# Three edits round a fused attention loop: accumulators copied by ScalarE, maxima split by GpSimd, row-max tiles placed by VectorE's other work

**Trace summary.** One profiled execution on the slowest core, in us unless ns is written; L12 is line 12 of the kernel. 1 busy time (PEld: TensorE's weight loads), 2 busy tenths in 40 slices (PEclk: granted clock), 3 DMA queues, 4 the chain that ended last, 5 costly groups with the idle time before them and its releaser, 6 DMA issues.

```text
span 2395.2 us, 33358 instructions
## 1 busy us (share of the span) xinstructions
PE 2180.2 (91%) x11786; PEld 831.7 (35%) x11786; DVE 1814.2 (76%) x3544; ACT 1189.7 (50%) x1309; POOL 230.2 (10%) x276
## 2 busy tenths in 40 slices
PE   4868999999988999999997889679999999999898
PEld 2532333333333333333332345422333333332455
DVE  6469888888777888888888656578989898894321
ACT  2313555655434666666653342125666666668111
POOL 2330014102221000000000002110000000000100
PEclk8978999999899999999999899878999999999899
DMA  7874031312003204004013003225004022000100
GB/s 207 191 249 72 2 51 23 56 18 45 21 21 65 47 2 71 2 1 72 2 54 57 24 18 91 81 79 72 2 2 72 2 31 43 2 2 1 40 18 18
DMA packets 96971, 115.33 MB, mean 48 GB/s; under 512 B 11871, under 2 KB 80370, under 8 KB 96434
## 3 DMA queue, kind: packets, MB, share of 16 engines
q1 hardware_dynamic: 95730, 110.37, 21.9%
q0 software_dynamic: 1088, 2.89, 0.5%
HBM read 70.43 MB, written 43.06 MB: 47 GB/s over the span
## 4 chain that ended last, share of the span: by engine, by line
PE 60%; DVE 9%; issue 2%; ACT 1%; POOL 0%; DMA 0%; SPq 0%; POOLq 0%; DVEq 0%; ACTq 0%
PE ps L1336 17%; PE ps L1314 15%; PE ps L1368 14%; DVE mxb L1764 4%; PE ps L1490 4%; PE ps L1247 3%; PE ps L1499 2%; PE ps L1433 1%; PE ps L1254 1%; PE ps L1237 1%; PE ps L1346 1%; PE ps L1248 1%; DVE z L1678 1%; DVE st L1667 1%; ACT arena L1033 0%
## 5 line engine op out<-in xcount | busy, mean ns | idle before, releaser
L1033 ACT ACTIVATE arena<-ps 128x1024 f32<-128x1024 f32 (+4 forms) x1152 | 1077.4, 985 | 760.5 <-PE ps L1368 759.4
L1764 DVE TENSOR_REDUCE mxb<-ps 128x1 f32<-128x512 f32 (+4 forms) x2304 | 1350.5, 644 | 132.9 <-PE ps L1314 114.6
L1314 PE MATMUL ps<-arena 96*128 96x512 bf16 (+2 forms) x2688 | 787.2, 349 | 82.5 <-DVE mxb L1764 58.2
L1368 PE MATMUL ps<-arena 99*128 99x512 bf16 (+3 forms) x2304 | 655.4, 374 | 6.2 <-DMA arena<-scr_m 5.7
L1336 PE MATMUL ps<-arena 128*32 128x512 f32 (+4 forms) x4608 | 602.2, 595 | 3.5 <-ACT arena L1033 1.9
L1314 PEld LDWEIGHTS ps<-arena 96*128 96x128 bf16 x2688 | 216.9, 98 | 708.0 <-issue 596.9
L1368 PEld LDWEIGHTS ps<-arena 99*128 99x128 bf16 (+1 forms) x2304 | 214.8, 99 | 235.7 <-ACT arena L1033 32.1
L1336 PEld LDWEIGHTS ps<-arena 128*32 128x32 f32 (+1 forms) x4608 | 91.4, 108 | 195.6 <-issue 174.0
L809 POOL TENSOR_TENSOR rs<-ve,mhalf 128x4 f32<-128x4 f32 (+1 forms) x34 | 35.1, 1034 | 872.0 <-DVE ve L1673 719.2
L895 POOL TENSOR_SCALAR_AFFINE_SELECT arena<-arena 128x256 f32<-128x256 f32 x128 | 51.8, 412 | 374.3 <-ACT arena L1033 373.3
L1490 PE MATMUL ps<-xT,arena 128*128 128x512 f32 x192 | 84.8, 602 | 1.2 <-ACT xT L974 1.2
(11 more groups left out here) (230 smaller groups left out, 1304.7 us busy)
## 6 DMA issues: line engine op xcount, KB each, us to landing
arena<-scr_k SPq DMA_DIRECT2D x72, 256.0 KB, 8.3
arena<-scr_q SPq DMA_DIRECT2D x60, 256.0 KB, 12.5
scr_v<-arena SPq DMA_DIRECT2D x12, 1024.0 KB, 5.7
arena<-scr_v SPq DMA_DIRECT2D x12, 1024.0 KB, 17.4
scr_k<-arena SPq DMA_DIRECT2D x36, 256.0 KB, 3.2
scr_q<-arena SPq DMA_DIRECT2D x36, 256.0 KB, 2.3
arena<-scr_q SPq DMA_DIRECT2D x48, 64.0 KB, 2.4
scr_m<-mparts SPq DMA_DIRECT2D x144, 4.0 KB, 1.4
```

The lines of the kernel that those rows point to most:

```text
L1033: act.activation(probs[2 * (s % 2) + pair][0:kn, :, c0:CH], ps[0:kn, 2 * pair:2 * pair + 2, c0:CH], ACT.Exp, scale=scales[plan.units[u][0] ...
L1314: mm = pe.matmul(ps[:, b, at:at + n], sq[0:QROWS, j, q0:q0 + P], sk[0:QROWS, j, kb * CH:kb * CH + n], start=True, stop=not masked)
L1368: mm = pe.matmul(ps[0:kn, j, c0:CH], sk[0:QROWS + 3, j, kt * P:kt * P + kn], sq[0:QROWS + 3, j, qc * CH + c0:qc * CH + CH], start=True, st ...
L1764: dve.tensor_reduce(dst, ps[:, b, 0:nj * n].rearrange("p (j n) -> p j n", j=nj), AX.X, ALU.max).then_inc(ring_free, 1)
```

**Old kernel.**

| | before |
|---|---|
| median of 3 runs | 2391.54 us (2390.18 to 2396.34) |
| profiled execution: time, span | 2397.26 us, 2395.2 us |
| mean granted TensorE clock | 0.952 |
| busy: TensorE, VectorE, ScalarE, GpSimd | 91%, 76%, 50%, 10% |
| TensorE without work, 320 to 800 us (causal half of run 1) | 38.2 us |
| 800 to 1240 us (context half of run 1) | 8.9 us |
| 1240 to 1400 us (end of run 1, with B2 pieces) | 23.9 us |
| accumulator copy L1792 on VectorE | 48 x 687 ns, 33.0 us in all |
| four splitting operations L1781 to L1784, medians | 215, 280, 214, 280 ns, 48 times each |

**Computes.**

```python
scores = jnp.einsum('bhqd,bhkd->bhqk', Q, K)
if masked:
    scores = jnp.where(causal, -jnp.inf, scores)
att = softmax(scores / sqrt(sk))      # exp(x - row maximum) / sum
out = jnp.einsum('bhqk,bhkd->bhqd', att, V)
```

**Modification.** Three edits. The accumulator's copy goes from VectorE (`take_acc` between slots 1 and 2 of a unit's first step) to ScalarE, after the two exponentials of that step. VectorE keeps the negation of the maxima (L1779), which empties the bank, and the four splitting operations go to GpSimd. And the plan is laid out twice: the second time every step's length, by which the tiles are dealt out, is shortened by the VectorE time in nanoseconds (`WORK`) of the other pieces that the first layout put into it, with 50 ns as the least. The plan's order of the other pieces is made by the same code as before.

```diff
+WORK = {"last_max": 200, "turn_max": 320, "turn_acc": 640, "B1_o": 620, "B1_wo": 1950, "B1_norm": 1350, "B1_x": 620, "B1_q": 1500,
+        "B2_o": 620, "B2_wo": 1950, "B2_norm1": 1350, "B2_h": 620, "B2_wf": 1950, "B2_norm2": 3100, "B2_norm3": 750}
...
+        self.work = [0.0] * (len(self.steps) + 1)
+        self.lay(run)
+        self.work = [sum(WORK.get(i[0], 0) for slot in w for i in slot) for w in self.where]
+        self.lay(run)
...
+    def lay(self, run):
...
-        for _, _, c0, _, _ in self.steps:
-            self.at.append(self.at[-1] + 8 * (CH - c0) / 2.4 + 240)
+        for s, (_, _, c0, _, _) in enumerate(self.steps):
+            self.at.append(self.at[-1] + max(50.0, 8 * (CH - c0) / 2.4 + 240 - self.work[s]))
...
+            def split_max(run, u):          # on GpSimd
+
+                step, n = sem(f"max_step_{run}"), START + 3 * u
+                empty(pool, PLANS[run].ring, ("turn_max", u))
+                pool.wait_ge(sem(f"max_out_{run}"), START + u * 48)
+                pool.tensor_copy(mparts[:, 0, :], mneg[:, :]).then_inc(step, 1)
+                pool.wait_ge(step, n + 1)
+                pool.tensor_tensor(mres[:, :], mneg[:, :], mparts[:, 0, :], ALU.subtract).then_inc(step, 1)
+                pool.wait_ge(step, n + 2)
+                pool.tensor_copy(mparts[:, 1, :], mres[:, :]).then_inc(step, 1)
+                pool.wait_ge(step, n + 3)
+                pool.tensor_tensor(mparts[:, 2, :], mres[:, :], mparts[:, 1, :], ALU.subtract)\
+                    .then_inc(sem(f"max_split_{run}"), 1)
...
+                def take_acc(u):            # on ScalarE
+                    act.wait_ge(sem(f"pv_{run}"), START + (plan.start[1:] + [len(plan.steps)])[u])
+                    if u > 1:
+                        full(act, plan.ring, ("turn_acc", u - 2))
+                    act.activation(accS[:, u % 2, :], ps[:, ACC, :], ACT.Copy).then_inc(sem(f"acc_out_{run}"), 1)
...
+                    if kt == 0 and u > 0:
+                        take_acc(u - 1)
+                take_acc(len(plan.units) - 1)
...
                     b = full(dve, ring, ("turn_max", u))
-                    dve.wait_ge(sem(f"max_out_{run}"), START + u * 48)
                     dve.wait_ge(sem(f"max_split_{run}"), START + u)
                     dve.tensor_scalar(mneg[:, :], ps[0:QT, b, 0:P], -1.0, None, ALU.mult).then_inc(ring_free, 1)
-                    empty(dve, ring, ("turn_max", u))
-                    link(dve.tensor_copy(mparts[:, 0, :], mneg[:, :]))
-                    link(dve.tensor_tensor(mres[:, :], mneg[:, :], mparts[:, 0, :], ALU.subtract))
-                    link(dve.tensor_copy(mparts[:, 1, :], mres[:, :]))
-                    dve.tensor_tensor(mparts[:, 2, :], mres[:, :], mparts[:, 1, :], ALU.subtract)\
-                       .then_inc(sem(f"max_split_{run}"), 1)
-
-                ends = plan.start[1:] + [len(plan.steps)]
-
-                def take_acc(u):
-
-                    dve.wait_ge(sem(f"pv_{run}"), START + ends[u])
-                    dve.tensor_copy(accS[:, u % 2, :], ps[:, ACC, :]).then_inc(sem(f"acc_out_{run}"), 1)
...
-                    if kt == 0 and u > 0:
-                        take_acc(u - 1)
...
-                take_acc(len(plan.units) - 1)
```

More of the change, by code:

```diff
@@ L143, in __init__ @@
             self.steps += [(u, *t) for t in steps_of(a, qc)]
+        self.work = [0.0] * (len(self.steps) + 1)
+        self.lay(run)
+        self.work = [sum(WORK.get(i[0], 0) for slot in w for i in slot) for w in self.where]
+        self.lay(run)
+        self.tail = [("turn_acc", len(self.units) - 1)]
+        self.order = self.head + [i for w in self.where for slot in w for i in slot] + self.tail
+        self.ring = Ring(str(run), [i for i in self.order if i[0] not in self.NO_ENTRY], (), (4, 5, 6))
+    def lay(self, run):
         n = len(self.steps)
@@ L197, in __init__ @@
         self.sp.sort(key=lambda e: e[0])
-        self.tail = [("turn_acc", len(self.units) - 1)]
-        self.order = self.head + [i for w in self.where for slot in w for i in slot] + self.tail
-        self.ring = Ring(str(run), [i for i in self.order if i[0] not in self.NO_ENTRY], (), (4, 5, 6))
     def first_tiles(self, u):
@@ L325 @@
     "scalar": ["proj_t", "part_mid", "tanh_done", "gates_out", "silu_sh", "silu_moe", "silu_3", "q3_hi", "q3_mid", "ring_act_M"]
-    + [f"xT_{p}" for p in PASSES] + [f"exp_{r}" for r in RUNS],
+    + [f"xT_{p}" for p in PASSES] + [f"{n}_{r}" for n in ("exp", "acc_out") for r in RUNS],
     "vector": ["part_hi", "part_rest", "v_staged", "ln_var", "gate_in", "gate_diff", "onehot", "picked", "rows_new",
@@ L329 @@
                "q2_hi", "expert_at", "masked", "added_0", "added_1", "down_done", "up_done", "fw_ready", "ring_free_M"]
-    + [f"{n}_{r}" for n in ("ring_free", "mx_ready", "max_split", "acc_out", "normed") for r in RUNS],
+    + [f"{n}_{r}" for n in ("ring_free", "mx_ready", "normed") for r in RUNS],
     "gpsimd": ["consts", "staging", "part_lo", "ln_rstd", "ctx_pad", "res_B1", "causal_cut", "q2_mid", "q2_lo", "q3_lo", "bias_step", "bias_made", "o_taken_O3_0",
-               "o_taken_O3_1", "ones_made"],
+               "o_taken_O3_1", "ones_made"] + [f"{n}_{r}" for n in ("max_step", "max_split") for r in RUNS],
     "sync": [*(f"x_in_{t}" for t in range(NC)), "index_in", "bias_in", "weights_in", "weights_c", "later_in",
@@ L896, in cut_future @@
                                        pattern=[[0, 2], [1, P]], channel_multiplier=-1).then_inc(sem("causal_cut"), 1)
+            for item in plan.head:
+                if item[0] == "turn_max":
+                    split_max(1, item[1])
             for s in range(len(plan.steps)):
@@ L907, in _ @@
                         split_q2(item[1])
+                    elif item[0] == "turn_max":
+                        split_max(1, item[1])
                     else:
@@ L954, in _ @@
                     ask_rstd(item)
+            for item in PLANS[2].order:
+                if item[0] == "turn_max":
+                    split_max(2, item[1])
             pool.wait_ge(sem("normed_2"), START + 1)
@@ L1776, in split_max @@
                     b = full(dve, ring, ("turn_max", u))
-                    dve.wait_ge(sem(f"max_out_{run}"), START + u * 48)
                     dve.wait_ge(sem(f"max_split_{run}"), START + u)
                     dve.tensor_scalar(mneg[:, :], ps[0:QT, b, 0:P], -1.0, None, ALU.mult).then_inc(ring_free, 1)
-                    empty(dve, ring, ("turn_max", u))
-                    link(dve.tensor_copy(mparts[:, 0, :], mneg[:, :]))
-                    link(dve.tensor_tensor(mres[:, :], mneg[:, :], mparts[:, 0, :], ALU.subtract))
-                    link(dve.tensor_copy(mparts[:, 1, :], mres[:, :]))
-                    dve.tensor_tensor(mparts[:, 2, :], mres[:, :], mparts[:, 1, :], ALU.subtract)\
-                       .then_inc(sem(f"max_split_{run}"), 1)
-                ends = plan.start[1:] + [len(plan.steps)]
-                def take_acc(u):
-                    dve.wait_ge(sem(f"pv_{run}"), START + ends[u])
-                    dve.tensor_copy(accS[:, u % 2, :], ps[:, ACC, :]).then_inc(sem(f"acc_out_{run}"), 1)
                 def norm_acc(ring, u):
                     b = full(dve, ring, ("turn_acc", u))
+                    if u > 0:
+                        empty(dve, ring, ("turn_acc", u - 1))
                     _, g, qc = plan.units[u]
```

**Effect.** Run time went down by 2.2%.

The changed kernel takes 2339.7 us (median of 4 runs, 2337.5 to 2340.6) against 2390.91 us (4 runs): a ratio of 0.978, 95% interval 0.9763 to 0.9797, faster by some 51 us.

What follows compares the result with a forecast made beforehand. TensorE was taken to bound the attention loops, with gains only where it waits for VectorE in the first loop. From 2391.5 us, less 22 for waits and 7 for clock, plus 1 for moved work: about 2363 us, range 2336 to 2391.

Steps and rivals of the forecast that it cites:

- That TensorE bounds the loops and stands idle behind VectorE's turns: Attention loops: TensorE bounds them, but idles 38.2 and 23.9 us in the first loop's causal half and end, VectorE being late.
- the third attention's loop has nothing to give: Third attention's loop: TensorE was busy 199.81 of 200 us at full clock, so nothing can be won there.
- VectorE over 80% busy at the end of the first loop: First loop's causal half and end: VectorE, over 80% busy, is late with single banks of the ring.
- The turn that the prediction read: One turn of the maxima: VectorE held from 413.80 to 416.79 us, TensorE then idle 2.36 us; most of that goes.
- 22 us of TensorE's waits for VectorE's reductions: First loop, row-max tiles: about half of 45.2 us in 65 waits for VectorE's reductions should go, 22 us.
- 7 us by the clock: First loop: with fewer breaks of TensorE its clock, fallen to 0.87 and 0.91 in places, returns some 7 us.
- 1 us for GpSimd's longer chain and ScalarE's copy: The moved work on GpSimd and ScalarE should mostly hide; 1 us is taken off the gain for it.
- The context half of that loop, "nearly so": First loop's context half: TensorE is nearly full, busy 39.31 of 40 us; gains lie in the causal half and the end.
- That dealing fewer row-max tiles round the layer pieces: Around layer pieces: dealing by VectorE's remaining time thins tiles where the rest of the 45.2 us lies; long pieces still spill.
- The rival by which the kernel would be slower: ScalarE's later copy costs TensorE 0.6 us at each of 48 unit ends, 10 us won: about 2410 us; slower has chance 0.13.

**Why the prediction was right, and its sum too small.**

**The main cause.** The kernel became 51 us faster, 2390.91 to 2339.7 us, mainly because the four small operations that split a unit's maxima left VectorE. With that move alone the kernel took 2364.45 us against 2392.91, 28 us less; with everything but that move it took 2380.63 us, 41 us more than the whole change; and when VectorE was given four operations of the same sizes to do in vain each time, the move's whole gain went, and the kernel took 2404.93 against 2389.12 us (11 of the 16 us above the kernel before fit these operations, which ran longer beside GpSimd's; this was not tried apart). VectorE empties the three PSUM banks through which TensorE's row-max tiles (the scores made a second time, for the maxima) pass, in a fixed order; while it works at a turn of the maxima, the end of a unit's tiles, TensorE can run out of banks. With the move alone TensorE's idle time in the first loop (the causal attention and the first one over the context) fell from 84.2 to 68.4 us, 0.5 us for each of its 32 units, where the four operations had taken 0.99 us.

**That TensorE bounds the loops and stands idle behind VectorE's turns, and that the third attention's loop has nothing to give.** Right: over the first loop TensorE's idle time went from 84.1 us (1222 less 1137.9 busy) to 46.9 (1174 less 1127.1), and the loop of the third attention, full before, got only 3.2 us shorter (547.4 to 544.2). The prediction called VectorE over 80% busy at the end of the first loop as well; that holds for the 40 us that it read there, while over 1240 to 1400 us it was busy 113.28 of 160 us, 71%.

**The turn that the prediction read.** It showed VectorE held for 2.99 us at one turn and TensorE then idle for 2.36 us, and expected most of that to go. The direction was right, but this turn was the longest of 48: its four operations took 2.68 us from the first to the end of the last, against a median of 1.09. A pause in the context half was 0.55 us on the mean (8.3 us in 15 waits).

**22 us of TensorE's waits for VectorE's reductions, half of the 45.2 us counted before, and 7 us by the clock.** This sum was too small. By the same count, from 320 us on, the waits went to 18.8 us, and one of 4.8 us among these is for a long normalization, which before stood elsewhere with 6.3 us; so the reductions' own waits fell from 45.2 to 14.0 us. The count began at 320 us, while the loop begins at 190, and from there they were 54.0 us before and 18.9 after. In all the loop lost 37.3 us of idle time, where the prediction had 22. It also lost 10.7 us of TensorE's busy time at the same 6763 matmuls, while the granted clock rose in three of its four stretches (0.98 to 0.99, 0.96 to 0.97, 0.92 to 0.93). That is in the direction of the 7 us, but its size is open: executions of the kernel before lay between 2386.7 and 2397.3 us at clocks from 0.958 to 0.952, and the profiled one was the slowest.

**1 us for GpSimd's longer chain and ScalarE's copy.** About right: the four operations took 1.40 us on GpSimd instead of 0.99, and one wait of TensorE for the maxima, at the end of the first loop, grew from 5.7 to 7.0 us.

**The context half of that loop, "nearly so", as if it had nothing to give.** This step failed. A pause of 0.55 us in each of its units of some 29 us is 2% of a stretch that looks full. With both moves and the old dealing that half went from 459 to 449 us, and TensorE's waits for the reductions there from 8.3 to 0.5 us. A share of 98% over 459 us still leaves 9 us.

**That dealing fewer row-max tiles round the layer pieces (projections and normalizations) takes away the rest of the waits.** Half right. The stretches with such pieces did become 18 and 23 us shorter with the new dealing alone, but the prediction had no term for what the tiles cost where they went: 8 us more in the first units, 18 us more in the context half, and 8 us in the loop of the third attention, where tiles then fell behind turns that the splitting still held up. Alone it won 8 us net (2385.23 against 2392.91). Beside the two moves it was worth 14 us (2353.8 without it, 2339.7 with it). The dealing prices a turn at 0.32 us, which fits VectorE's negation alone (0.28 us) and not a turn with the splitting (0.28 and 0.99 us); that the low price is why it did so little alone is argued, and a higher price was not tried.

**The rival by which the kernel would be slower: ScalarE's copy holds TensorE up at each unit end.** It did not: with the copy alone the third attention's loop took 546.9 us against 547.4, and the kernel 2384.53 against 2392.91 us.

**What to carry to other kernels.**

When one engine empties the buffers of the engine that bounds, price its small side work by the wait behind it and not by its busy share: VectorE was 76% busy, and yet 0.99 us taken off it at each turn took 0.5 us of idle time off TensorE in the loop where TensorE waited behind those turns, and none in the loop where it did not. Such work may go to a slower engine that is idle, if its result is not needed soon: in the one place where it was, the wait grew by 1.3 us. A schedule that keeps work away from full steps only moves it, so a prediction needs a term for the place that it goes to.

**What the runs showed of the hardware.**

- Work of GpSimd can lengthen small VectorE operations beside it. In the kernel before, a cast of 16x128 took 0.22 us in the median and 1.09 us at the worst, during a GpSimd operation of 1.25 us; 6 of the 17 splitting operations that ran beside work of GpSimd were longer than usual, and none of the other 175. When VectorE did four such operations at each turn while GpSimd split the maxima, its second cast took 0.38 us and its second subtraction 0.37 us in the median, while the first ones kept 0.22 and 0.28. The Trainium skill's page "GPSIMD Engine Reference", section Specifications, says that the two share their interfaces to SBUF and contend when VectorE has two SBUF inputs or runs in a mode that uses two ports; the longer subtractions, which have two SBUF inputs, agree with it. The cast has one, and no run here shows in which mode it ran. The reductions, which read PSUM, did not get longer: 644 ns on the mean before, 646 after.
- The introduction of the Trainium skill's page "GPSIMD Engine Reference" calls GpSimd the wrong choice for elementwise work, as VectorE is about twice as fast at it. Here GpSimd took 417 ns against 280 for a subtraction and 281 against 215 for a cast of 16x128, so 1.5 and 1.3 times as long, and the move paid nonetheless (2364.45 against 2392.91 us), since it was VectorE's time that TensorE waited for.
